# A fused graph network kernel: attention scores from fp16 parts, inverse sums spread by GpSimd, routing hops through TensorE

### What does this kernel compute?

```python
x = x + relu(attention(layernorm(x), adj, heads=8)) @ Wo       # masked softmax over 256 nodes, 32 features a head
z = layernorm(x); cg = sinkhorn(z @ gate_w, iterations=8)      # 8192 tokens x 8 experts
vals, idx = top_k(cg.T, 32)                                    # 32 tokens for each of 8 experts
out = (z[idx] @ experts) * (vals > 0.5)
x = x + scatter_add(out, idx) / (count(idx) + 1)
x = x + gat(elu(gat(layernorm(x), W1, heads=4)), W2, heads=1)  # leaky relu, masked softmax over nodes
z = layernorm(x); c = softmax(z @ mixer_w.T + mixer_b)         # 8 experts
x = x + sum_k(c[k] * (z @ expert_weights[k].T + expert_biases[k]))
```

### Which lines change?

1. q and k are kept as fp16 high and low parts. ScalarE writes the high parts in the two copies it had; VectorE makes both low parts, right behind the inverse sums. A unit of scores is 12 fp16 matmuls (three products, two heads, two row halves) with the heads innermost; TensorE waits for `qk_lo_kept` before it reuses the bank.
2. VectorE takes the inverse of 128x16 sums only; GpSimd spreads it to `rinv_wide` between the two inverse roots of a frame.
3. On VectorE `keep_probs(2)` goes between the first two row maxima of the next frame, and the first normalisation behind oT and gates.
4. The four halves of the tail stand differently: 0 | 1 and 2 | 3 instead of 0 and 1 | 2 and 3, the middle ones right behind the last Wo product.
5. Both hops through DRAM go: TensorE selects with columns of the identity, 32 small products after 6 halves, 24 more after another 9; VectorE reads the candidates from PSUM. The last match_replace of two searches is dropped.
6. `w2_att` and `mixer_parts` go behind the routed rows' low part; the W2 product behind the routed tile's halves.
7. ZT_AT 25 to 22, LATE 27 to 24; one more `xl` buffer for late tiles; a half between the second turning of the routed rows and the routed halves; in the expert product the experts are innermost.
8. The steep terms of tiles 0 and 1 are stored (ACT), scattered (GpSimd, two DMAs ahead of xl's) and loaded (SP) as a small tensor `adst`, so that the first relus don't wait for `xl`. The second inverse root goes ahead of the x scatter; `keep_xl` of the last tile goes between the exponentials of the first second-loop frame.

```diff
@@ SyncE, middle @@
-            sp.wait_ge(s_step, BM_TOP)
-            sp.dma_start(cand_v_dram, top[:, :]).then_inc(s_dma2, 16)
-            sp.dma_start(cand_i_dram, top_f[:, :]).then_inc(s_dma2, 16)
...
-            sp.dma_start(tok_row[:, :], flat[0].partition_broadcast(P)).then_inc(s_dma2, 16)
...
+            sp.wait_ge(adst_scattered, 32)
+            for g in range(2):
+                sp.dma_start(adst_first[g][:, :, :], tiles(adst_dram[g * N:g * N + N, :])).then_inc(adst_loaded[g], 16)
             sp.wait_ge(routed_stored, 64)
@@ GpSimd, frame @@
                 if has(-2):
                     inverse_root1(i - 1, g, var2_ready, rstd2_ready)
+                if has(-1):
+                    p, q = near(i, g, -1)
+                    pool.wait_ge(rinv1_ready.sem, rinv1_ready.now(p, q + 1))
...
+                    nc.gpsimd.tensor_copy(rinv_wide[:, :, :].rearrange("p t (h d) -> p (t h) d", d=DK),
+                                          rinv[q][:, :].unsqueeze(2).broadcast_to([P, NT * NH, DK]))\
+                        .then_inc(rinv_spread.sem, 1)
                 if has(2):
                     inverse_root1(i + 1, g, var_ready, rstd_ready)
@@ GpSimd, middle @@
+            pool.wait_ge(adst_stored, 32)
...
             scatter(asrc_dram, routed_terms, asrc_scattered)
+            scatter(adst_dram, routed_steep, adst_scattered)
             scatter(xl_dram, routed_rows, routed_stored)
@@ ScalarE, frame @@
-                    nc.scalar.activation(qT[h][:, :, :], big4(0)[:, 0:KD, :], ACT.Copy, scale=QSCALE / SPLIT ** 4)
-                    nc.scalar.copy(kT[h][:, :, :], big4(0)[:, KD:2 * KD, :]).then_inc(q_kept.sem, 1)
+                    nc.scalar.activation(q_hi[h][:, :, :], big4(0)[:, 0:KD, :], ACT.Copy, scale=QSCALE / SPLIT)
+                    nc.scalar.activation(k_hi[h][:, :, :], big4(0)[:, KD:2 * KD, :], ACT.Copy, scale=1 / SPLIT)\
+                        .then_inc(q_kept.sem, 1)
@@ ScalarE, second loop: relus @@
-                    act.wait_ge(xl_loaded2[h].sem, xl_loaded2[h].now(j))
+                    if has(-1):
+                        act.wait_ge(xl_loaded2[h].sem, xl_loaded2[h].now(j))
+                        steep = xl[h][:, k, XF + H1:XW]
+                    else:
+                        act.wait_ge(adst_loaded[h], 16)
+                        steep = adst_first[h][:, k, :]
@@ TensorE, scores @@
-                        for b in range(2):
-                            c, at = (2 * u + b) // HC, (2 * u + b) % HC * DK
-                            ins = nc.tensor.matmul(big[at_big][:, b, t * N:t * N + N],
-                                                   qT[g][at:at + DK, c, t * P:t * P + P], kT[g][at:at + DK, c, :],
-                                                   start=True, stop=True)
+                        for n, (qp, kp) in enumerate(((q_hi, k_hi), (q_hi, k_lo), (q_lo, k_hi))):
+                            for b in range(2):
+                                c, at = (2 * u + b) // HC, (2 * u + b) % HC * DK
+                                ins = nc.tensor.matmul(big[at_big][:, b, t * N:t * N + N],
+                                                       qp[g][at:at + DK, c, t * P:t * P + P], kp[g][at:at + DK, c, :],
+                                                       start=(n == 0), stop=(n == 2))
@@ TensorE, frame @@
-                    pe.wait_ge(q_kept.sem, q_kept.now(j, h + 1))
+                    pe.wait_ge(qk_lo_kept.sem, qk_lo_kept.now(j, h + 1))
@@ TensorE, tail: behind the last Wo product, ahead of transposing z @@
+                    if not has(-1):
+                        pe.wait_ge(rinvT_kept.sem, rinvT_kept.now(i - 1, g + 1))
+                        halves(1, 2)
@@ TensorE, middle @@
-            k = halves(k, 16)
-            pe.wait_ge(setup_step, SPLIT_STEPS + W1_STEPS + 4)
-            product(work[1][:, 0:D + 2], lambda c: ones[:, :], lambda c: w2_sb[:, c, :], KF).then_inc(s_mm, 1)
+            k = halves(k, 6)
+            pe.wait_ge(s_step, BM_TOP)
+            for b, src in ((0, top), (1, top_f)):
+                for c in range(CH):
+                    ins = nc.tensor.matmul(work[b][0:NE, c * TOP:c * TOP + TOP], ident[:, c::CH], src[:, :],
+                                           start=True, stop=True)
+                ins.then_inc(s_mm, 1)
+            k = halves(k, 9)
+            pe.wait_ge(s_step, BM_SLOT)
...
+            for e in range(NE):
+                ins = nc.tensor.matmul(work[0][:, e * TOP:e * TOP + TOP], ident[0:NE, e:e + 1].broadcast_to([NE, P]),
+                                       slot[:, 0, :], start=True, stop=True)
...
+            k = halves(k, 4)
+            pe.wait_ge(setup_step, SPLIT_STEPS + W1_STEPS + 4)
+            product(work[1][:, 0:D + 2], lambda c: ones[:, :], lambda c: w2_sb[:, c, :], KF).then_inc(s_mm, 1)
             halves(k, 2 * B - k)
@@ VectorE, frame @@
-                    nc.vector.reciprocal(rinv_wide[:, :, :].rearrange("p t (h d) -> p (t h) d", d=DK),
-                                         rowsum[q][:, :].unsqueeze(2).broadcast_to([P, NT * NH, DK]))                        .then_inc(rinv1_ready.sem, 1)
+                    nc.vector.reciprocal(rinv[q][:, :], rowsum[q][:, :]).then_inc(rinv1_ready.sem, 1)
+                if has(1):
+                    v.wait_ge(q_kept.sem, q_kept.now(j, h + 1))
+                    low_part(q_lo[h][:, :, :], big4(0)[:, 0:KD, :], q_hi[h][:, :, :], QSCALE / SPLIT)
+                    low_part(k_lo[h][:, :, :], big4(0)[:, KD:2 * KD, :], k_hi[h][:, :, :], 1 / SPLIT)\
+                        .then_inc(qk_lo_kept.sem, 1)
```

More of the change, by code:

```diff
@@ L753, in frame @@
                     nc.scalar.copy(rinvT[:, :, :], turned_sums).then_inc(rinvT_kept.sem, 1)
-                if has(-2) and not has(0):
-                    keep_xl(0 if has(-1) else 1)
+                if has(-2) and not has(-1):
+                    keep_xl(0)
+                    keep_xl(1)
                 if has(1):
@@ L776, in _ @@
                     nc.scalar.copy(zrT[:, :, :], work2(0)).then_inc(s_all, 1)
+                if n == LATE - 1:
+                    act.wait_ge(s_mm, M_ZT2)
+                    nc.scalar.activation(zrT_parts[:, 0, :, :], work2(0), ACT.Copy, scale=SPLIT).then_inc(s_all, 1)
                 keep_xl(n)
@@ L852, in frame2 @@
                     exps(0)
+                    if not has(0):
+                        keep_xl(B)
                     exps(1)
@@ L1102, in _ @@
             ins.then_inc(s_mm, 1)
-            k = halves(k, 2 * LATE - k)
+            k = halves(k, 2 * LATE - 1 - k)
             pe.wait_ge(s_step, BM_Z2)
             transposes(work2(0), zr).then_inc(s_mm, 1)
+            k = halves(k, 1)
             pe.wait_ge(routed_low, 1)
@@ L1357, in frame @@
                     row_max1(0)
+                if has(-1):
+                    keep_probs(p, q, 2)
+                if has(0):
                     row_max1(1)
@@ L1399, in frame @@
                     row_max1(3)
-                if has(2):
-                    first_norm()
                 if has(-1):
@@ L1414, in frame @@
                         .then_inc(gates_kept.sem, 1)
+                if has(2):
+                    first_norm()
                 if link.k < 4 * g + 4:
@@ L1489, in _ @@
                 chain(nc.vector.max_index(top_at[:, 8 * r:8 * r + 8], top[:, 8 * r:8 * r + 8], key[:, :]))
-                chain(nc.vector.match_replace(key[:, :], top[:, 8 * r:8 * r + 8], key[:, :], -1.0))
+                if r < TOP // 8 - 1:
+                    chain(nc.vector.match_replace(key[:, :], top[:, 8 * r:8 * r + 8], key[:, :], -1.0))
             chain(nc.vector.tensor_copy(top_f[:, :], top_at[:, :]))
             assert step[0] == BM_TOP
-            v.wait_ge(weights2_in, 10 * 16)
-            w2_att(0)
-            w2_att(1)
-            v.wait_ge(s_dma2, 4 * 16)
-            chain(nc.vector.tensor_copy(cand2[:, :], cand[:, :]))
+            cand = work[0][0:NE, :]
+            v.wait_ge(s_mm, M_CAND)
+            chain(nc.vector.tensor_copy(cand2[:, :], cand))
             for r in range(TOP // 8):
@@ L1574, in _ @@
             low_part(zrT_parts[:, 1, :, :], work2(0), zrT_parts[:, 0, :, :], SPLIT).then_inc(routed_low, 1)
+            v.wait_ge(weights2_in, 10 * 16)
+            w2_att(0)
+            w2_att(1)
+            mixer_parts()
+            v.sem_inc(weights2_ready, 1)
             def frame2(i, g, has):
```

116 lines of the change are left out of this document (59 added, 57 removed).

### What did one profiled run look like?

The page is one execution under the profiler, slowest core; times in us unless marked ns, Lnnn a source line. Parts: engine busy times, 40 slices in busy tenths (PEclk is TensorE's granted clock), DMA queues, the critical chain, the costliest instruction groups (busy, mean ns, idle before and its releaser), DMA issues.

```text
span 1567.0 us, 33996 instructions
## 1 busy us (share of the span) xinstructions
PE 1462.4 (93%) x10342; PEld 1012.7 (65%) x10342; DVE 1255.8 (80%) x3985; ACT 1093.6 (70%) x3183; POOL 462.0 (29%) x318
## 2 busy tenths in 40 slices
PE   6899999999999997897679999999999999999997
PEld 4677777777777774443356666666666666666663
DVE  6899999999999985872038888888888888888886
ACT  4677778787777783432477777777777777777761
POOL 2111112111112110022434435435435335345320
PEclk9999999999999999999889999999999999999999
DMA  4122222222222213975612222222222222222200
GB/s 134 50 68 80 67 74 67 80 71 77 67 74 67 68 55 111 301 196 170 209 56 75 74 81 81 74 81 81 74 81 80 75 81 72 78 86 65 64 15 20
DMA packets 108302, 136.20 MB, mean 87 GB/s; under 512 B 16938, under 2 KB 78410, under 8 KB 107996
## 3 DMA queue, kind: packets, MB, share of 16 engines
q1 hardware_dynamic: 86172, 109.46, 22.2%
q10 hardware_dynamic: 21440, 24.52, 5.0%
q0 software_dynamic: 640, 1.60, 0.3%
HBM read 91.84 MB, written 43.71 MB: 86 GB/s over the span
## 4 chain that ended last, share of the span: by engine, by line
PE 36%; DVE 9%; issue 3%; ACT 1%; DMA 1%; POOL 1%; DVEq 0%; ACTq 0%; POOLq 0%
PE big L1123 16%; PE big L902 8%; PE work L902 7%; DVE x L1631 3%; PE turn L1139 2%; DVE acc L1605 1%; PE big L896 1%; DVE x L1627 1%; DVE z L1272 1%; DVE stats L1262 1%; PE big L1156 1%; PE big L1192 1%; DMA xl_dram<-xl,dest_u 1%; DVE mv L1266 0%; PE work L1212 0%
## 5 line engine op out<-in xcount | busy, mean ns | idle before, releaser
L1605 DVE SCALAR_TENSOR_TENSOR acc<-big,coef_low,acc 128x256 f32<-128x256 f32 x448 | 216.7, 484 | 47.8 <-PE big L1123 33.2
L721 ACT ACTIVATE probs<-masked,negmax 128x256 f32<-128x256 f32 x512 | 254.0, 507 | 0.0
L554 POOL TENSOR_TENSOR rstd<-var,minus_half 128x2 f32<-128x2 f32 x96 | 67.8, 707 | 554.5 <-DVE var L1268 554.5
L1341 DVE CUSTOM_DVE_ANT_0 masked<-big,mask_nm 128x256 f32<-128x256 f32 x512 | 183.6, 420 | 12.7 <-PE big L958 4.3
L666 POOL TENSOR_TENSOR wide_masked<-wide,mask_ds 128x1024 f32<-128x1024 f32 x64 | 184.7, 2910 | 21.2 <-POOL mask_ds L611 8.8
L1123 PE MATMUL big<-ew_hi,z_hi 128*128 128x512 f16 x512 | 153.0, 380 | 0.4 <-DVE acc L1605 0.3
L1123 PE MATMUL big<-ew_lo,z_hi 128*128 128x512 f16 x512 | 152.8, 380 | 0.0
L1123 PE MATMUL big<-ew_hi,z_lo 128*128 128x512 f16 x512 | 152.8, 380 | 0.0
L958 PE MATMUL big<-kT,qT 32*128 32x256 f32 x1024 | 144.8, 402 | 1.2 <-ACT v L758 1.0
L653 POOL TENSOR_TENSOR masked<-wide,mask_ds 128x512 f32<-128x512 f32 x32 | 40.6, 1270 | 343.1 <-ACT wide L862 343.1
L969 PE MATMUL turn<-ident,probs 128*128 128x128 f32 x1024 | 136.0, 276 | 0.6 <-ACT probsT L686 0.3
(11 more groups left out here) (260 smaller groups left out, 3193.7 us busy)
## 6 DMA issues: line engine op xcount, KB each, us to landing
xl_dram<-xl ACTq DMA_DIRECT2D x27, 520.0 KB, 5.1
xl<-xl_dram SPq DMA_DIRECT2D x27, 520.0 KB, 3.5
wide<-asrc_dram SPq DMA_DIRECT2D x27, 512.0 KB, 3.9
x_in<-in_x_dram SPq DMA_DIRECT2D x32, 256.0 KB, 2.7
adj_in<-in_adj_dram SPq DMA_DIRECT2D x32, 256.0 KB, 3.0
x_keep<-in_x_dram SPq DMA_DIRECT2D x32, 256.0 KB, 2.9
x_dram<-x SPq DMA_DIRECT2D x32, 256.0 KB, 2.1
zt_dram<-z2T SPq DMA_DIRECT2D x32, 256.0 KB, 2.0
```

The lines of the kernel that those rows point to most:

```text
L721: ins = nc.scalar.activation(probs[u % 2][:, k, :], masked[u % 2][:, k, :], ACT.Exp, bias=negmax[g][:, u, k:k + 1], scale=-1.0, accum_out= ...
L1341: ins = nc.vector.tensor_tensor_reduce(masked[u % 2][:, k, :], big4(0 if u == 0 else 1)[:, k, :], mask_nm[g][:, k % 2, :], -1.0, -2 * MASK ...
L1605: ins = nc.vector.scalar_tensor_tensor(out=acc[cg][:, t, :], in0=bank[t][:, b * D:b * D + D], scalar=coef_low[cg][:, t, 2 * two + b:2 * tw ...
```

### How fast was the old version?

| | |
|---|---|
| runs | 1569.27, 1571.35, 1576.85 us; median 1571.35 |
| profiled execution | 1568.79 us, of it span 1567.0 us |
| mean granted clock of TensorE | 0.982 of 2.4 GHz |
| busy: PE, DVE, ACT, POOL | 1462.4 (93%), 1255.8 (80%), 1093.6 (70%), 462.0 (29%) us |
| first loop; its tail; middle; second loop | to about 580; to 623; to 767; to 1567 us |

### Faster or slower?

Run time went down by 3.9%.

The changed kernel takes 1510.57 us (median of four runs, 1508.28 to 1513.68) beside 1570.44 of the kernel before (four runs as well): ratio 0.9612, 95% interval 0.958 to 0.9644. Its profiled execution took 1510.32 us, span 1508.5. The forecast was 1518 with 1495 to 1545, on the profiled execution 52.7 us less; the spans differ by 58.5. The direction and size held, the shares did not: the loop gave 11 us more than forecast, the tail and the middle together 13.4 instead of 16.7, and the second loop took 2.2 back.

What follows compares the result with a forecast made beforehand. TensorE was taken to bound the first loop and, with its waits, the middle. Loop -36, tail -7.7 and middle -9 sum to -52.7 on 1568.8: 1516.1 us, 1518 as a median, range 1495 to 1545.

Steps and rivals of the forecast that it cites:

- part 1: First loop: fp16 scores cut a unit from 1.06 to 0.85 us; 128 units give 27 us.
- Rival A: First loop: a load waits for the record in flight on its row group; unit 1.43, whole 1591 us; chance 0.08.
- C: First loop: entering and leaving 32-row groups costs little with fp16; unit 0.70, 19 us less, 1499; chance 0.13.
- The new wait: First loop: TensorE needs both low parts before turned sums; 2.8 us of work in 3.9, cover 1.1 less 0.21.
- part 2: First loop: short inverse plus GpSimd spread (1.9 us) removes the turned sums' 0.34 us wait; 31 frames, 10.5 us.
- B: First loop: GpSimd's spread takes about 3 us or stands behind mask_nm; +19, 1537 us; chance 0.16.
- E: First loop: a chain through ScalarE and VectorE bounds the frame at 17.7 us; 1543 to 1550 us; chance 0.05.
- part 3: First loop's tail: reciprocal's wait goes (-1.7), one half fewer before last Wo product (-1.9), wait filled (-4.0); -7.7 us.
- two halves now fill the wait, -4.0: First loop's tail: two halves fill TensorE's 4.04 us wait for z, saving 4.0 us.
- part 4: Middle: top-k without DRAM brings token numbers 11 to 13 us earlier; -9 us, bounds -14 and -2.
- the forecast 4 to 8: Middle's end: last copy of a half and second exponentials come some 4 to 8 us behind TensorE's last half.
- rival D: Middle: gives nothing, as TensorE is 90% busy there and added products eat the waits; 1527 us; chance 0.15.

Runs made afterwards that it cites:

- loop-only run: Changed kernel with the tail's halves, the hops through DRAM and the two places (ZT_AT, LATE) as before: 1514.25 us, ratio 0.9655.
- early iotas: Changed kernel with GpSimd's two iotas and two casts ahead of the first loop: 1507.6 us; also with three halves moved 1507.1, and relus earlier too 1504.85.

### Why the prediction held, and where it did not

**The unit (part 1) was mis-sized.** Forecast 0.85, measured 0.76, as the rest beyond the pairs is 0.11 and not the fp32 unit's 0.19. 128 x 0.09 = 11.5 us, which is the loop's -47.3 against -36 (to the last scores(3)). The mechanism (two row groups at once, loads hidden) held, and fp32 scores put back cost what the sizes say. Rival A is out, C was half right.

**The new wait** held: slack 0.56 of the 0.9 us worked out. What the prediction did not have is its price in the first frames, 3 us.

**The inverse sums (part 2)**: the wait went as forecast, with a spread of 0.61 instead of 1.9; B and E are out. But the 0.34 us was the smaller part of its worth: the run with the wide inverse lost 99 us.

**The tail (part 3)**: -8.9 to the last gates against -7.7. The step that failed is "two halves now fill the wait, -4.0": the wait moved to the next stage. At the sinkhorn's start GpSimd was now late, TensorE waited 2.7 us in both traces of the changed kernel, and in one of them the clock fell as well: 4.8 and 2.4 us came back. With the halves as before the stages from the last scores(3) to the first normalise take no longer than with them moved, within the scatter (176.5 us beside 173.8 to 177.0). Why the median of that run is slower all the same stays open.

**The middle (part 4)**: tokens came 12.6 us sooner relative to the cg step (46.5 to 33.8), as forecast, and the small products took 4.2 us for 5. In the first trace the net is -4.5 for -9, and TensorE's share +2.1 for -4.2: 3.64 and 2.71 of waits, 2.9 of the late halves' time and 0.5 in the experts' product went, but 4.2 for the small products came, 1.6 for the product over duplicates at 1.2 GHz, 1.2 in front of the experts' product, and 2.2 and 2.8 at the gate step, together +2.3. The last two are the price of the tail that is told above: it falls into this stretch, which begins at the last gates. The run with the tail's halves as before has no such price, and there the part is worth what was forecast: 139.5 us to the last half for 143.4 before, and 147.1 to the first normalise for 156.3, -9.2.

The share that the forecast gave to the hops looks too large, though. The loop-only run, with DRAM hops and old places, has -6.3 already (149.9 to the first normalise, 138.7 to the last half), so in these two traces hops and places give 2.9, and none of it on TensorE: its 4.1 us wait for the routed rows goes and 4.2 us of small products come, as rival D said. They bring the first normalise nearer to the last half, 7.6 us behind it instead of 11.3. In the changed kernel these are 6.3 us, within the forecast 4 to 8, before 12.9. Which of the other edits of the middle gives the 6.3 of -9.2 was not tried.

**The second loop** wasn't in the sum: from the first normalise to the end 2.2 us were lost. Its first layer's group ran partly at 1.2 GHz (granted clock 0.63, 6.02 us; before 1.00 and 3.72). Why the clock differs behind the same wait of 1.17 us is open, and in the other traces this stretch takes 788.1 to 791.3 us, in the kernel before 788.3, so part of it may be chance.

The loop's miss of -11.3 and the others' (tail -1.2, middle +4.5, second loop +2.2) have opposite signs, so the whole, -58.5 for -52.7, came nearer than its parts. That is luck.

### What carries over to other kernels?

When one engine sets the pace, count its records' rest at entry and exit from the new form, not the old one. Before moving a part from a busy engine, see what queues behind it: here a 3.35 us operation cost 0.34 us before the change and 3 us a frame after it. And a wait that is filled is gone only if the next stage's engines are ready sooner, so look up who starts next and how long it must prepare. Where a small operation takes many times its usual time, see what the other engines were running when it ended.

### What did the runs show of the hardware?

In the eight traces with the casts in their place and the changed tail, the all-reduce on GpSimd started 5.99 to 6.16 us after the last cast; in the three with early iotas it started 5.57 to 5.61 us after the last power, the inverse root. Only where the maxima came later (the kernel before and the two runs with the tail's halves as before) did it follow them at once. The Trainium skill, "GPSIMD Engine Reference", 2.1 Instruction dispatch, says that the first call to a freshly loaded kernel pays about 6 us without a visible instruction; the runs agree in size, and that it is such a load is not shown by them.

With a head's three products in a row, records of both row groups still started some 10 ns apart, pair after pair at 0.11 us, loads of 93 ns hidden. The Trainium skill, "TensorE: Matmul & The Clock Gate", Part 3, The mechanism, has loads overlap with records in flight only where the row group differs; here no gap for a load shows between the three products of one row group, so the measured unit of 0.76 us decides against that rule. The same section names the background weight buffer as another way for a load to go ahead; the unit would fit that, but no run shows where the loads went.
